# A two-layer graph network on one core: the node stage between the edge loops, its layer norms and who normalises

**Profiler page.** The page is one execution under the profiler, slowest core; times in us unless marked ns, Lnnn a source line. Parts: engine busy times, 40 slices in busy tenths (PEclk is TensorE's granted clock), DMA queues, the critical chain, the costliest instruction groups (busy, mean ns, idle before and its releaser), DMA issues. The chain is left out here.

```text
span 2572.7 us, 54823 instructions
## 1 busy us (share of the span) xinstructions
PE 2049.7 (80%) x11789; PEld 1677.7 (65%) x11790; DVE 1674.6 (65%) x3743; ACT 1203.6 (47%) x3809; POOL 1718.0 (67%) x1787
## 2 busy tenths in 40 slices
PE   4799989999999999964856778777787777778774
PEld 2688888999899889854434555555555555555553
DVE  5667666444444444456657777777777777787764
ACT  4444444444444444435734444454445445454454
POOL 3677777777777777720027777777777777777771
PEclk9555555555555555567876777777767777777776
DMA  6544444444444444450699666666666666666651
GB/s 162 144 118 129 122 120 123 128 130 129 130 129 130 130 129 132 142 86 2 252 322 280 164 160 159 159 161 158 160 159 157 160 157 159 159 156 159 158 121 37
DMA packets 278266, 377.84 MB, mean 147 GB/s; under 512 B 69924, under 2 KB 216657, under 8 KB 278211
## 3 DMA queue, kind: packets, MB, share of 16 engines
q0 software_dynamic: 84560, 235.19, 34.7%
q1 hardware_dynamic: 189946, 140.21, 19.9%
q10 hardware_dynamic: 3708, 1.84, 0.3%
HBM read 321.30 MB, written 57.39 MB: 147 GB/s over the span
## 5 line engine op out<-in xcount | busy, mean ns | idle before, releaser
L1945 POOL DMA_INDIRECT kv_<-kv,idx_ x912 | 876.2, 961 | 477.6 <-issue 262.4
L1259 POOL DMA_INDIRECT kv<-kv,idx x808 | 792.2, 980 | 259.6 <-issue 234.0
L1379 PE MATMUL psum<-msg,oh 128*128 128x128 f32 x1616 | 610.5, 481 | 37.0 <-issue 34.1
L2340 PE MATMUL psum<-q,oht_ 128*128 x2736 | 360.0, 255 | 222.7 <-DVE prod_ L2173 197.2
L2340 PEld LDWEIGHTS psum<-q,oht_ 128*128 128x128 bf16 x2736 | 262.4, 104 | 345.5 <-issue 283.5
L1379 PEld LDWEIGHTS psum<-msg,oh 128*128 128x128 f32 x1616 | 425.3, 322 | 62.4 <-issue 62.3
L1326 DVE TENSOR_TENSOR prod<-kv,psum 128x512 f32<-128x512 f32 x202 | 138.8, 687 | 457.5 <-DMA kv<-kv,idx 453.4
L1381 PEld LDWEIGHTS psum<-msg,oh 128*128 128x128 f32 x1616 | 429.7, 325 | 0.0
L2372 PE MATMUL psum<-msg_,oh_ 128*48 128x144 f32 x1824 | 346.5, 354 | 16.5 <-ACT oh_ L2124 12.4
L1381 PE MATMUL psum<-msg,oh 128*128 128x8 f32 x1616 | 343.5, 286 | 0.0
L1369 PE MATMUL psum<-q,oht 128*128 x2424 | 306.8, 299 | 43.3 <-DVE prod L1326 41.9
(11 more groups left out here) (324 smaller groups left out, 2414.3 us busy)
## 6 DMA issues: line engine op xcount, KB each, us to landing
rows_<-key_rows SPq DMA_DIRECT2D x228, 128.0 KB, 3.9
rows<-local_rows SPq DMA_DIRECT2D x202, 128.0 KB, 3.3
table<-out_ SPq DMA_DIRECT2D x228, 78.8 KB
kv<-qkv SPq DMA_DIRECT2D x25, 660.0 KB
kv_<-kv,idx_ POOLq DMA_INDIRECT x912
kv<-kv,idx POOLq DMA_INDIRECT x808
q_parts<-q_parts SPq DMA_DIRECT2D x25, 480.0 KB
q<-q_parts SPq DMA_DIRECT2D x25, 480.0 KB, 7.5
```

What stands on the lines that cost most here:

```text
L1259: pool.indirect_dma_start(kv[:, s, i, :], None, net.kv0, bass.IndirectOffsetOnAxis(ap=idx[:, s, i:i + 1], axis=0))\
L1379: pe.matmul(net.psum[:, cols(blocks[i] * D, D)], oh[:, s, i, :], msg[:, s, i, 0:D], start=False, stop=False, skip_group_check=True)
L1945: pool.indirect_dma_start(kv[:, s, i, :], None, net.kv1, bass.IndirectOffsetOnAxis(ap=idx[:, s, i:i + 1], axis=0))\
L2340: last = pe.matmul(ps[:, i * D:(i + 1) * D], oht[:, o, i * P:(i + 1) * P], q1[:, cols(groups[i] * (3 * D) + part * D, D)], start=(part == ...
```

**Timings so far.**

- time, median of 3: 2590.78 us (2584.82 to 2593.92)
- the profiled execution, its own time: 2575.05 us
- its span in the profile: 2572.7 us
- busy: TensorE / VectorE / ScalarE / GpSimd: 80% / 65% / 47% / 67%
- granted TensorE clock, mean over the span: 0.655
- node stage in the trace: from about 1125.6 us (first division) to 1321.2 us (last store issued)

**Reference program.**

```python
h_attn = (wV / (z[:, :, None] + 1e-06)).reshape(n, D)
x = h + (h_attn @ Wo + bo)
x = _ln(x, ln1_g, ln1_b)
y = jax.nn.relu(x @ W1 + b1) @ W2 + b2
x = _ln(x + y, ln2_g, ln2_b)
return x
...
x = x + _L0_gnn_ref(h, src, dst, ...)
h = jnp.maximum(_layernorm(x, axis=-1), 0.0)
# layer 1, for each of R = 5 relations, q, k and v of all nodes:
q = jnp.einsum('eh,khd->ekd', x_dst, W_Q[r])
k = jnp.einsum('eh,khd->ekd', x_src, W_K[r])
v = jnp.einsum('eh,khd->ekd', x_src, W_V[r])
```

**Patch.**

- Two additions of a vector, bo to the residual `net.h` and the second norm's beta to `net.x`, leave the node stage. They are made in ten pieces among the unrolled steps of the layer-0 edge loop (`residuals`, PEELED 18 to 21), and their rows are loaded there.
- The division of the attention sums is made in two pieces, blocks 0 to 15 and 16 to 24.
- The statistics of a block are taken on VectorE one block behind `take` and `take2`, not in a pass after them.
- The copy of `src1` out of PSUM goes from VectorE to ScalarE, ahead of the first square root.
- The first norm is applied on VectorE (`centre`, one tensor_scalar for a block, five to a chunk), no longer on ScalarE. The second is applied on ScalarE for the first three chunks and on VectorE for the last two.
- The third norm has its aggregation, square root and scale for each chunk, and ScalarE applies it three blocks ahead of the projections (LEAD = 3), between their evacuations.

```diff
-        PEELED = 18
+        PEELED = 21
...
+            it.load(sp)
             over_turns(sp, L0.steps, load)
...
+    def residuals(self, dve):
+
+        dve.wait_ge(self.rows_loaded, 32)
+        for j, tile in enumerate((self.net.h, self.net.x)):
+            for c in range(0, NB, CHUNK):
+                part = tile[:, c:c + CHUNK, :]
+                self.chain(dve, dve.tensor_tensor(part, part, spread(self.added_rows[:, j, :].unsqueeze(1),
+                                                                     [P, CHUNK, D]), ALU.add))
+                yield
...
-            pieces = chain(it.last_items(dve), it.derive(dve))
+            pieces = chain(it.last_items(dve), it.derive(dve), it.residuals(dve))
...
                 ins.then_inc(ready, 1)
                 dve.wait_ge(ready, n)
 
+            def centre(c):
+                for b in range(c, c + CHUNK):
+                    dve.tensor_scalar(t1[:, b, :], net.h[:, b, :], net.rstd[:, b:b + 1], net.shift[:, b:b + 1],
+                                      ALU.mult, ALU.add).then_inc(v_done, 1)
+                done[0] += CHUNK
+                dve.wait_ge(v_done, done[0])
+
 
             chain(dve.tensor_scalar(zr[:, :], ps[:, Z:Z + NB * H], 1e-6, None, ALU.add))
             chain(dve.reciprocal(zr[:, :], zr[:, :]))
-            dve.tensor_tensor(t1[:, :, :].rearrange("p b (h d) -> p (b h) d", d=DH),
-                              ps[:, 0:NB * D].rearrange("p (n d) -> p n d", d=DH),
-                              spread(zr[:, :].unsqueeze(2), [P, NB * H, DH]), ALU.mult).then_inc(ready, 1)
-            dve.wait_ge(bo_loaded, 16)
-            chain(dve.tensor_tensor(net.h[:, :, :], net.h[:, :, :], row(0), ALU.add))
+            for first, last in ((0, 16), (16, NB)):
+                dve.tensor_tensor(t1[:, first:last, :].rearrange("p b (h d) -> p (b h) d", d=DH),
+                                  ps[:, first * D:last * D].rearrange("p (n d) -> p n d", d=DH),
+                                  spread(zr[:, first * H:last * H].unsqueeze(2), [P, (last - first) * H, DH]),
+                                  ALU.mult).then_inc(ready, 1)
+
+            def spread_of(b, turn):
+
+                dve.wait_ge(taken, b + (NB * turn + 1))
+                dve.bn_stats(block_of(net.st, b), block_of(net.h, b)).then_inc(stats, 1)
 
             def take(b, k, first):
                 dve.wait_ge(product, b + 1)
                 dve.tensor_tensor(block_of(net.h, b), ps[:, (2 + k) * BANK:(2 + k) * BANK + D],
                                   block_of(net.h, b), ALU.add).then_inc(taken, 1)
+                if there(b - 1):
+                    spread_of(b - 1, 0)
 
             over_blocks(dve, take)
-            dve.wait_ge(taken, NB)
-            layer_norm_stats(dve, net, net.h, stats, aggr, 1)
+            spread_of(NB - 1, 0)
+            layer_norm_stats(dve, net, net.h, stats, aggr, 1, collect=False)
             layer_norm_scale(dve, net, std_ready, scale_ready, 1)
-            dve.wait_ge(src_turned, 1)
-            dve.tensor_copy(net.src1[:, :], ps[:, 4 * BANK:6 * BANK]).then_inc(src_taken, 1)
-            dve.wait_ge(w_loaded, 16 * (2 + len(names)))
+            dve.wait_ge(scale_ready, 2)
+            dve.wait_ge(w_loaded, 16 * (3 + len(names)))
             for c in range(0, NB, CHUNK):
                 part = slice(c, c + CHUNK)
-                dve.wait_ge(normed, c + CHUNK)
-                chain(dve.tensor_tensor(t1[:, part, :], t1[:, part, :], row(1, CHUNK), ALU.mult))
-                signal(dve.tensor_tensor(t1[:, part, :], t1[:, part, :], row(2, CHUNK), ALU.add), 2 + c // CHUNK)
-
-                chain(dve.tensor_tensor(net.h[:, part, :], t1[:, part, :], row(3, CHUNK), ALU.add))
+                centre(c)
+                chain(dve.tensor_tensor(t1[:, part, :], t1[:, part, :], row(0, CHUNK), ALU.mult))
+                signal(dve.tensor_tensor(t1[:, part, :], t1[:, part, :], row(1, CHUNK), ALU.add), 3 + c // CHUNK)
+
+                chain(dve.tensor_tensor(net.h[:, part, :], t1[:, part, :], row(2, CHUNK), ALU.add))
 
             def take2(b, k, first):
                 dve.wait_ge(product, b + (NB + 1))
                 dve.tensor_tensor(block_of(net.h, b), ps[:, (6 + k) * BANK:(6 + k) * BANK + D],
                                   block_of(net.h, b), ALU.add).then_inc(taken, 1)
+                if there(b - 1):
+                    spread_of(b - 1, 1)
+
+            def scale_block(n):
+                part = slice(n * CHUNK, (n + 1) * CHUNK)
+                dve.wait_ge(std3, n + 1)
+                dve.reciprocal(net.rstd3[:, part], net.rstd3[:, part]).then_inc(scale3, 1)
+                dve.wait_ge(scale3, 2 * n + 1)
+                dve.scalar_tensor_tensor(out=net.shift3[:, part], in0=mv3[:, part, 0], scalar=-1.0, in1=net.rstd3[:, part],
+                                         op0=ALU.mult, op1=ALU.mult).then_inc(scale3, 1)
 
             over_blocks(dve, take2)
-            dve.wait_ge(taken, 2 * NB)
-            layer_norm_stats(dve, net, net.h, stats, aggr, 2)
+            spread_of(NB - 1, 1)
+            layer_norm_stats(dve, net, net.h, stats, aggr, 2, collect=False)
             layer_norm_scale(dve, net, std_ready, scale_ready, 2)
+            dve.wait_ge(scale_ready, 4)
             for c in range(0, NB, CHUNK):
                 part = slice(c, c + CHUNK)
-                dve.wait_ge(normed, NB + c + CHUNK)
-                chain(dve.tensor_tensor(t1[:, part, :], t1[:, part, :], row(4, CHUNK), ALU.mult))
-                chain(dve.tensor_tensor(t1[:, part, :], t1[:, part, :], row(5, CHUNK), ALU.add))
+                if c < FIRST:
+                    dve.wait_ge(centred, c + CHUNK)
+                else:
+                    centre(c)
+                chain(dve.tensor_tensor(t1[:, part, :], t1[:, part, :], row(3, CHUNK), ALU.mult))
                 chain(dve.tensor_tensor(net.x[:, part, :], t1[:, part, :], net.x[:, part, :], ALU.add))
+                if c:
+                    scale_block(c // CHUNK - 1)
                 for b in range(c, c + CHUNK):
                     dve.bn_stats(net.st[:, b, :], net.x[:, b, :]).then_inc(stats, 1)
-            layer_norm_stats(dve, net, net.x, stats, aggr, 3, collect=False)
-            layer_norm_scale(dve, net, std_ready, scale_ready, 3)
+                dve.wait_ge(stats, 2 * NB + c + CHUNK)
+                n, at = c // CHUNK, c // CHUNK * AGGR
+                st, mv, tmp = (t[:, part, :] for t in (net.st, mv3, net.tmp_rows))
+                mean, var, half, both = mv[:, :, 0], mv[:, :, 1], tmp[:, :, 0], tmp[:, :, 1]
+                dve.tensor_tensor(mean, st[:, :, 1], st[:, :, 4], ALU.add).then_inc(aggr3, 1)
+                dve.tensor_tensor(half, st[:, :, 1], st[:, :, 4], ALU.subtract).then_inc(aggr3, 1)
+                dve.tensor_tensor(both, st[:, :, 2], st[:, :, 5], ALU.add).then_inc(aggr3, 1)
+                dve.wait_ge(aggr3, at + 3)
+                dve.tensor_scalar(mean, mean, 0.5, None, ALU.mult).then_inc(aggr3, 1)
+                dve.tensor_tensor(half, half, half, ALU.mult).then_inc(aggr3, 1)
+                dve.tensor_scalar(both, both, 1.0 / D, None, ALU.mult).then_inc(aggr3, 1)
+                dve.wait_ge(aggr3, at + 6)
+                dve.scalar_tensor_tensor(out=var, in0=half, scalar=0.25, in1=both, op0=ALU.mult, op1=ALU.add)\
+                    .then_inc(aggr3, 1)
+            scale_block(NB // CHUNK - 1)
 
             def split(b, k, first):
                 dve.wait_ge(evacuated, (b + 1) * R)
...
 
 
             over_blocks(act, copy)
+            act.wait_ge(src_turned, 1)
+            act.copy(net.src1[:, :], ps[:, 4 * BANK:6 * BANK]).then_inc(src_taken, 1)
             layer_norm_std(act, net, eps, aggr, std_ready, 1)
-            normalize(act, net, t1, net.h, ACT.Identity, scale_ready, 1, normed)
 
             def ff(b, k, first, do=(True, True)):
                 if do[0]:
...
             over_blocks(act, ff)
             ff(NB, 1, False, (False, True))
             layer_norm_std(act, net, eps, aggr, std_ready, 2)
-            normalize(act, net, t1, net.h, ACT.Identity, scale_ready, 2, normed)
-            layer_norm_std(act, net, eps, aggr, std_ready, 3)
-            normalize(act, net, net.h, net.x, ACT.Relu, scale_ready, 3, normed)
+            act.wait_ge(scale_ready, 4)
+            for b in range(FIRST):
+                act.activation(t1[:, b, :], net.h[:, b, :], ACT.Identity, bias=net.shift[:, b:b + 1],
+                               scale=net.rstd[:, b:b + 1]).then_inc(centred, 1)
+
+            def deviation(n):
+                part = slice(n * CHUNK, (n + 1) * CHUNK)
+                act.wait_ge(aggr3, (n + 1) * AGGR)
+                act.activation(net.rstd3[:, part], mv3[:, part, 1], ACT.Sqrt, bias=eps[:, 0:1], scale=1.0)\
+                    .then_inc(std3, 1)
+
+            def normal(b):
+                if b % CHUNK == 0:
+                    act.wait_ge(scale3, 2 * (b // CHUNK + 1))
```

(48 more changed lines are left out.)

**Forecast.** The prediction took the node stage as serial, with TensorE, VectorE and ScalarE waiting for one another at each norm. Its terms, -2.5, -2, +4.5, -4.7 and -15, summed to minus 19.7 us: 2571 us, range 2559 to 2584.

**Outcome.** Change in run time: -0.55%.

The changed kernel takes 2575.17 us (median of 7, 2569.91 to 2578.30), the kernel before 2591.12 us (7 executions, 2583.34 to 2593.92). The ratio is 0.9945 with a 95% interval of 0.9930 to 0.9959: 10.6 to 18.1 us faster. The profiled execution has a span of 2567.2 us, and its own time is 2569.91 us.

What follows compares the result with a forecast made beforehand.

Steps and rivals of the forecast that it cites:

- The forecast of 15 us for this part: Third norm and projections: projections begin behind the first chunk, first split about 25 us after the second scale, not 37; minus 15.
- nearly the limit: Projections: splits 3.34 us apart with 0.2 idle, so VectorE catches up only 0.1 to 0.15 us a block, 3 us in all.
- The failed step: Feed-forward, from the first norm's shift: VectorE also normalises and TensorE stops at its third product and restarts cold; plus 4.5 us.
- The normalisation: Feed-forward: VectorE's normalising adds 0.7 to 1 us a chunk, less 2.2 us of waiting for ScalarE: 2 to 3 us later.
- The other term: Feed-forward: TensorE stops at its third product until VectorE's addition, and restarting cold costs some 2 us more.
- The first norm: Node stage: the 4.93 us statistics pass hides under the products, but ScalarE copies src1 before its square root; minus 2 us.
- The attention projection: Node stage: the 3.48 us addition of bo leaves the path, TensorE's slow start eats a part; minus 2.5 us.
- the second norm: Node stage, after the feed-forward: the other 4.93 us pass of statistics hides; minus 4.7 us.
- the edge loop: Layer-0 edge loop: the addition of bo moved there is off the path; no cost was counted in the sum.
- The way to a slower end: Projections: activations between evacuations delay TensorE's banks, a block takes 4.3 us, not 3.34; about 2600 us; chance of slower 0.04.

**Why the prediction was right, and where it was off.**

Forecast was 2571 us with a range of 2559 to 2584; measured was 2575.17 us, faster, inside the range.

**Main cause.** The gain comes from the third layer norm: aggregated and scaled for each chunk of five blocks and applied by ScalarE three blocks ahead, between the evacuations of the projections. Put alone into the kernel before it gave 2570.65 us (ratio 0.9947, 0.9924 to 0.9969), as much as the whole change (0.9945). With that norm still scaled by chunks but applied to all blocks ahead of the projections, and the rest of the change kept, the time went to 2583.06 us (0.9980). Before, VectorE's chunks, 9.72 us of activations and the projections came one after another, and the first split of q stood 37.4 us behind the second norm's scale; now it stands 24.95 us behind.

**The forecast of 15 us for this part** was right in mechanism and near in size. The first split came 12.4 us earlier, as forecast, and the splits and stores took 4.5 us less, where 3 was forecast: VectorE found its data ready and took 3.04 us for a block, not 3.34, until it had caught up. The forecast called VectorE nearly the limit, to catch up 0.1 to 0.15 us a block. The limit was TensorE: in both kernels it was busy all of a 20 us window of the projections and took 3.34 us for a block's products. VectorE caught up 0.30 us a block for fifteen blocks, and the last nine splits came 3.2 to 3.4 us apart again. So what the change gains here is that TensorE begins its products for the projections earlier, 9.8 us behind the second norm's scale and not 31.7. Of these 22 us it lost about 5: it waited 2.2 us for a buffer that VectorE had to empty first, and it worked at a lower granted clock when it started (0.56 over 5.9 us) and when it went on (0.67 over 5.2 us).

What the forecast left out is the exit. The windows (window, length, PE, PEld, DVE, ACT, POOL, granted clock, DMA share, GB/s), first of the kernel before, in the projections and behind the last store's issue:

```profile
1260.00:1280.00 20.00, 20.00 (x67) 11.78 (x66) 18.06 (x25) 15.37 (x37) 0.00 (x0) 1.00 0.97 351
1321.20:1323.00 1.80, 0.00 (x0) 0.00 (x0) 0.00 (x0) 0.00 (x0) 0.00 (x0) 0.50 1.06 398
1323.00:1324.80 1.80, 0.00 (x0) 0.00 (x0) 0.00 (x0) 0.00 (x0) 0.00 (x0) 0.50 0.12 49
```

Then of the changed kernel:

```profile
1250.00:1270.00 20.00, 20.00 (x68) 11.76 (x67) 19.35 (x27) 16.63 (x44) 0.00 (x0) 1.00 1.03 368
1300.00:1312.00 12.00, 8.28 (x27) 4.57 (x25) 11.08 (x15) 6.69 (x15) 0.00 (x0) 1.00 1.04 369
1312.00:1315.00 3.00, 0.00 (x0) 0.00 (x0) 0.00 (x0) 0.00 (x0) 0.00 (x0) 0.50 0.95 346
1315.00:1318.70 3.70, 0.00 (x0) 0.00 (x0) 0.00 (x0) 0.00 (x0) 0.00 (x0) 0.50 0.07 26
```

From 1260 us on the kernel before moved 348 to 353 GB/s in its projections at a DMA share of 0.96 to 0.97; now it is 367 to 369 at 1.03 to 1.04. The next stage starts 6.75 us behind the last store's issue, not 3.64: 3.1 us given back. The exit follows the pace: in all four kernels whose splits came 3.04 us apart at the start it took 6.75 to 7.17 us, in the four at 3.34 us 3.64 to 4.14 us. Behind the last issue the DMA engines were nearly full for 3.0 us, not 1.8, which fits stores that run late; then they were nearly idle for 3.7 us, not 1.8, and why is not shown. No run changed the stores alone. Net, the part gave 13.8 us.

The Trainium skill (DMA: Bandwidth & Descriptors, "Where 436 GB/s comes from") puts the limit between HBM and SBUF at about 358 GB/s for a core. Here the trace sustained 367 to 369 over 60 us, about 3% above it; the measurement decides.

**The failed step is the feed-forward.** It was forecast 4.5 us slower, because VectorE now also applies the first norm; it became 7.0 us slower. The direction was right, and one of its two terms was too small. The normalisation was priced at 0.7 to 1 us for a chunk, less 2.2 us of waiting that it saves; that makes 1.3 to 2.8 us, which was rounded up to 2 to 3. The five tensor_scalar instructions of a chunk, each of 128 columns with two scalars for each partition, took 1.37 us in the trace, 1.40 with the step to the next instruction: 7.0 us for five chunks, less 2.2. That moved the first addition 4.9 us. The other term, what the restart of TensorE costs, was 2.2 us, where 2 were forecast. The windows of the changed kernel, the same columns:

```profile
1170.00:1180.00 10.00, 0.00 (x0) 0.00 (x0) 9.65 (x19) 0.43 (x2) 0.00 (x0) 0.60 0.04 3
1180.00:1186.00 6.00, 5.15 (x25) 5.18 (x26) 2.04 (x8) 1.78 (x6) 0.00 (x0) 0.52 0.02 4
1186.00:1206.00 20.00, 19.60 (x173) 19.20 (x172) 10.96 (x41) 15.46 (x56) 0.00 (x0) 1.00 0.00 1
```

TensorE did nothing for 10 us, and when VectorE came it worked about 6 us at the lower of its two levels (granted 0.52, 1.2 GHz) before it had the full 2.4 GHz; additions came 1.9 to 2.0 us apart there and 1.0 behind. With the first norm back on ScalarE, all else as changed, the two stretches took 6.8 us less and the kernel 2568.73 us, 6.4 us less by the medians and 4.7 by the ratios to the kernel before (0.9927, 0.9902 to 0.9952): in the trace this part of the change is a plain loss, in the time a likely one, as the two intervals overlap.

**The first norm** was forecast to give 2 us; it gave 3.0. Its pass of statistics (4.93 us) hides under the products as forecast, and two things now stand ahead of the square root: the copy of src1 (1.01 us), which VectorE had made behind the norm's scale, and ScalarE's table load (1.28 us), which had been over before VectorE's statistics were. The Trainium skill (ScalarE: Activation LUTs, "What ACT_TABLE_LOAD costs") has about 1283 ns for the load, and the trace agrees. **The attention projection** gave 2.9 us (2.5 forecast) and **the second norm** 4.6 us (4.7).

**Left out of the sum: the edge loop.** The two additions moved there were taken to be free. Around the ten steps that make them the loop took about 2.2 us more in the mean of four traces. In the stage the move saves 5.8 us on the kernel before and 7.9 on the changed one. Over the whole, the kernel before with this move alone had a ratio of 0.9987 (0.9971 to 1.0002), and the changed kernel without it 2574.45 us and 0.9954 (0.9937 to 0.9972), against 0.9945 with it: whether the move is worth nothing or some 4 us stays open.

Together, in the order attention projection, first norm, feed-forward, second norm, third norm with projections, edge loop: -2.9 -3.0 +7.0 -4.6 -13.8 +2.2 is -15.1 us, against -19.7 forecast and -10.6 to -18.1 measured. **The way to a slower end** was that activations between the evacuations hold up TensorE's banks. They did not: ScalarE had 16.63 us of work in 20 us of projections, and TensorE was busy for all 20 of them, as before.

**What to carry to other kernels.**

Putting a norm's work beside the stage that uses it pays until the next limit takes over: here the products then came as fast as TensorE makes them, 3.34 us for a block as before, and about a fifth of what this part gained came back at the exit. When two engines can apply a norm, give it to the one whose next task does not feed TensorE: VectorE's added 1.4 us for a chunk delayed the additions that free the products' banks, and TensorE paid once more at the low clock. And sum an off-path pass by what it leaves exposed: 4.93 us of hidden statistics gave 3.0 us where a copy and a table load came ahead of the square root, 4.6 us where nothing did.

**What the runs showed of the hardware that was not expected.**

- The same close of the edge loop, TensorE's last two groups of products, took 4.3 us in three of the eight profiled executions and 8.2 us in five. In the windows the granted clock was 1.00 in the three and 0.50 in the five, with TensorE busy for 4.4 to 5.0 of the 5 us ahead in all eight. It fell both ways with and without the moved additions, so single profiles can differ by 4 us there. Three of the kernels have the same edge loop, and they began the node stage at 1126, 1129 and 1137 us: one profile does not price a change ahead of it to better than some 10 us.
- A tensor_scalar of 128 x 128 f32 with two scalars for each partition costs 0.274 us from start to start (1.37 for five), while a tensor_tensor of 640 columns costs 0.83, or 0.17 for 128 columns. The Trainium skill (VectorE: DVE Perf Modes, "The perf-mode tier table") has tensor_scalar at twice the rate of tensor_tensor for f32 in SBUF at 2048 elements. At 128 columns and one instruction for each block nothing of that is seen here: it is the dearer one. How much of this is the operation and how much the short instruction no run separates; a single tensor_tensor of 128 columns, with one operand in PSUM, took 0.29 us.
